# Graph-network kernel: first score tiles ahead of the normalised rows, score pace by opening steps, two more GAT steps masked on TensorE

### What is the reference?

```python
h = relu(layernorm(x)); x = x + L0(h)   # softmax(mask(h Ws (h Wt)^T)) @ (h Wc)
h = relu(layernorm(x)); x = x + L1(h)   # 4 heads of 32: softmax(mask(QK^T/sqrt(32))) @ V, then Wo, bo
h = relu(layernorm(x)); x = x + L2(h)   # x*gate+bias, W, layernorm, GAT attention, + residual, elu
h = relu(layernorm(x)); x = x + L3(h)   # GAT attention
# GAT: e[i,j] = leaky_relu(s1[i] + s2[j], 0.2); softmax over the neighbours j of i; @ h
```

### Which lines change?

- Layer 1, before its first step: the first two score tiles stand ahead of the second half's rows; the low parts of Q and K (first half) come behind those rows. The transposes of the second half and its keys are done by pairs of tiles. The copies of the high parts into the stacked operands no longer wait for the low parts.
- Layer 1's steps: no score tiles in a step that opens a unit, three in every other one, beginning two steps in.
- Layers 2 and 3, second half of the nodes: statistics by pairs of tiles, rows by ScalarE (negated, undone in the relu's scale), transposes, relu and (layer 2) values by pairs.
- Layers 2 and 3, steps 8 and 9: the mask comes in by TensorE and GpSimd has no part in them; three operations change places around step 10.

```diff
@@ -50,16 +50,18 @@
 LAG = 3
-S1_RATE = 2.5
-S1_LEAD = -2.5
+S1_PACE = 3
+S1_LEAD = -6
 WARM_UP = 56
...
 AW = 2 * (DH + 1)
-ACT_ROWS = ((2, 0),)
+ACT_ROWS = ((2, 0), (2, 1), (3, 1))
+BY_PAIRS = ((1, 1), (2, 1), (3, 1))
+STATS_BY_PAIRS = ((2, 1), (3, 1))
 DVE_MASK = ()
-FUSED = (0, 1)
+FUSED = (0, 1, 8, 9)
 Z_PLACES, P_PLACES = 12, 8
@@ -118,10 +120,10 @@
 
-    put(("QK", 1, 1, 0), ("QK", 1, 0, 0), ("LN", 1, 1), ("QL", 1, 1, 0), ("QL", 1, 0, 0), ("V", 1, 0), ("WARM", 9, 4))
-    put(("NR", 1, 1), ("T", 1, 1), ("BIAS", 0), *s1(1, 0, 0, 0), ("WARM", 2, 4), ("QK", 1, 1, 1), *s1(1, 0, 1, 0))
-    put(*s1(1, 0, 2, 0), *s1(1, 0, 3, 0), ("V", 1, 1), *s1(1, 0, 0, 1), *s1(1, 0, 1, 1), ("WARM", 3, 3), *s1(1, 0, 2, 1))
-    put(*s1(1, 0, 3, 1), ("WARM", 5, 3), ("M", 1, 0), ("QL", 1, 1, 1), ("VL", 1, 0), ("VL", 1, 1))
+    put(("QK", 1, 1, 0), ("QK", 1, 0, 0), ("LN", 1, 1), ("V", 1, 0), *s1(1, 0, 0, 0), *s1(1, 0, 1, 0), ("WARM", 7, 3))
+    put(("NR", 1, 1), ("TP", 1, 1, 0), ("TP", 1, 1, 1), ("BIAS", 0), ("QL", 1, 1, 0), ("QL", 1, 0, 0), *s1(1, 0, 2, 0))
+    put(("QK", 1, 1, 1), *s1(1, 0, 3, 0), ("V", 1, 1), *s1(1, 0, 0, 1), *s1(1, 0, 1, 1), ("WARM", 3, 3), *s1(1, 0, 2, 1))
+    put(*s1(1, 0, 3, 1), ("WARM", 4, 3), ("M", 1, 0), ("QL", 1, 1, 1), ("VL", 1, 0), ("VL", 1, 1))
     put(*s1(1, 1, 0, 0), *s1(1, 1, 1, 0), *s1(1, 1, 2, 0))
@@ -142,9 +144,9 @@
 
-        owed += S1_RATE
+        opens = s > LAG and (s - LAG) % HT == 0
+        owed = 0 if opens else min(owed, 0) + S1_PACE
         rows = []
-        opens = s > LAG and (s - LAG) % HT == 0
         if opens:
...
@@ -171,12 +173,13 @@
         if layer == 2:
-            put(("LN", 2, 1), ("WARM", 12), ("NR", 2, 1), ("T", 2, 1), ("WARM", 3), *g[0][0][2:], g[1][0][0], ("V", 2, 1))
+            put(("LN", 2, 1), ("WARM", 12), ("NR", 2, 1), ("TP", 2, 1, 0), ("TP", 2, 1, 1), ("WARM", 2), *g[0][0][2:], g[1][0][0],
+                ("VP", 1, 0), ("VP", 1, 1))
             put(("SC", 2, 1), ("SA", 2, 0), ("V2", 0), ("LN2", 1), *g[1][0][1:3], ("WARM", 13), ("SV", 2, 1), ("SB", 2, 1))
...
             put(("T", 3, 0), ("WARM", 9), ("ELU", 1), ("LN", 3, 1), ("NR", 3, 1), ("SC", 3, 0), ("V", 3, 0), ("SV", 3, 0))
-            put(("T", 3, 1), ("SB", 3, 0), ("VC", 3, 0), *g[0][0][0:3], ("WARM", 2), ("SC", 3, 1), ("SV", 3, 1), ("WARM", 1))
+            put(("TP", 3, 1, 0), ("TP", 3, 1, 1), ("SB", 3, 0), ("VC", 3, 0), *g[0][0][0:3], ("WARM", 2), ("SC", 3, 1), ("SV", 3, 1), ("WARM", 1))
             put(("SB", 3, 1), ("SA", 3, 0), g[0][0][3], ("V", 3, 1), *g[0][1], ("WARM", 2), ("C", 3, 0), g[1][0][0])
...
@@ -193,7 +196,7 @@
         ahead[8] = exponent(8) + exponent(9)
-        ahead[10] = [("DIV", layer, 0, 0), *exponent(10), ("DIV", layer, 0, 1), *exponent(11), *exponent(12)]
+        ahead[10] = [*exponent(10), ("DIV", layer, 0, 0), *exponent(11), ("DIV", layer, 0, 1), *exponent(12)]
         ahead[11] = [("POS", 0)] * (layer == 2) + exponent(13)
...
@@ -206,8 +209,8 @@
                 put(("CM", layer, 1), ("SA", layer, 1))
-            if s == T:
-                put(("CB", layer, 1))
+            if s == (T if layer == 2 else T + 1):
+                put(("CM", layer, T), ("CB", layer, 1), ("CM", layer, T + 1))
         put(("DIV", layer, 1, 0), ("DIV", layer, 1, 1))
...
@@ -225,7 +228,22 @@
 
-HELD_BANK = {("QK", 0, 1, 0): 3, ("QK", 0, 1, 1): 4, ("T", 1, 0): 5, ("T", 1, 1): 3, ("QK", 1, 1, 1): 4, ("V", 1, 0): 6,
+TURNED = [item for item in SCHEDULE if item[0] in ("T", "TP")]
+STATS = [item[1:] for item in SCHEDULE if item[0] == "LN"]
+
+
+def turned(layer, hf, pair=1):
+
+    return TURNED.index(("TP", layer, hf, pair) if (layer, hf) in BY_PAIRS else ("T", layer, hf)) + 1
+
+
+def counted(layer, hf, pair=1):
+
+    rows = STATS[:STATS.index((layer, hf)) + 1]
+    return sum(2 if x in STATS_BY_PAIRS else 1 for x in rows) - (1 - pair)
+
+
+HELD_BANK = {("QK", 1, 1, 0): 4, ("QK", 0, 1, 0): 3, ("QK", 0, 1, 1): 4, ("T", 1, 0): 5, ("TP", 1, 1, 0): 3, ("TP", 1, 1, 1): 7, ("QK", 1, 1, 1): 4, ("V", 1, 0): 6,
              ("V", 1, 1): 5, ("V", 0, 0): 5, ("QK", 0, 0, 1): 6,
...
@@ -504,14 +524,25 @@
 
+            def stack_high(i, hf, h):
+
+                sp.wait_ge(hi_ready, nth("QK", 1, i, hf))
+                rows, dst = slice(h * DH, (h + 1) * DH), (st_q, st_k)[i][h]
+                for n in (0, 1) if i == 0 else (0, 2):
+                    sp.dma_start(dst[n * DH:(n + 1) * DH, cols_of(hf)], high1[i][rows, cols_of(hf)])\
+                        .then_inc(st_in[i][h][hf], 16)
+
+            def stack_low(i, hf, h):
+
+                sp.wait_ge(qk_ready, nth("QL", 1, i, hf))
+                rows, dst = slice(h * DH, (h + 1) * DH), (st_q, st_k)[i][h]
+                n = 2 if i == 0 else 1
+                sp.dma_start(dst[n * DH:(n + 1) * DH, cols_of(hf)], low1[i][rows, cols_of(hf)])\
+                    .then_inc(st_in[i][h][hf], 16)
+
             def stack(i, hf, h):
-
-                sp.wait_ge(qk_ready, nth("QL", 1, i, hf))
-                high, low, dst = high1[i], low1[i], (st_q, st_k)[i]
-                rows = slice(h * DH, (h + 1) * DH)
-                for n, src in enumerate((high, high, low) if i == 0 else (high, low, high)):
-                    sp.dma_start(dst[h][n * DH:(n + 1) * DH, cols_of(hf)], src[rows, cols_of(hf)])\
-                        .then_inc(st_in[i][h][hf], 16)
+                stack_high(i, hf, h)
+                stack_low(i, hf, h)
 
...
@@ -524,11 +555,15 @@
                 sp.dma_start(st_k[h][S1_ROW1:S1_ROW1 + 1, :], k_b[DK:DK + 1, :]).then_inc(st_row, 16)
-            for h in range(2):
-                stack(1, 0, h)
-                stack(0, 0, h)
-            for h in range(2):
-                stack(1, 1, h)
+            stack_high(1, 0, 0)
+            stack_high(0, 0, 0)
+            stack_low(1, 0, 0)
+            stack_low(0, 0, 0)
+            stack_high(1, 1, 0)
+            stack(1, 0, 1)
+            stack_low(1, 1, 0)
+            stack(0, 0, 1)
+            stack(1, 1, 1)
             for h in range(2, HEADS):
...
@@ -559,14 +594,39 @@
 
+            def transpose_pair(layer, hf, pair):
+                bk = take("TP", layer, hf, pair)
+                for n in range(2):
+                    t = hf * HT + 2 * pair + n
+                    pe.wait_ge(ln_ready, HT * (nth("NR", layer, hf) - 1) + 2 * pair + n + 1)
+                    last = pe.transpose(bk[:, tile_cols(n)], hn[:, t], ident_f[:])
+                last.then_inc(wk_full, 1)
+
+            def project_pair(hf, pair):
+                bk = take("VP", hf, pair)
+                pe.wait_ge(h_ready, turned(2, hf, pair))
+                for n in range(2):
+                    last = pe.matmul(bk[:, tile_cols(n)], h_t[:, tile_cols(hf * HT + 2 * pair + n)], w_sb["v2"][:],
+                                     start=(n == 0), stop=(n == 1), skip_group_check=True)
+                last.then_inc(wk_full, 1)
+
             def project_qk(layer, i, hf):
...
                     pe.wait_ge(w_in[1], 16 * 5)
-                pe.wait_ge(h_ready, nth("T", layer, hf))
                 weight = w_sb[("q", "k")[i] + str(layer)]
+                if (i, hf) == (1, 1) and layer == 1:
+                    pe.wait_ge(qk_ready, nth("QL", 1, 1, 0))
+                    for pair in range(2):
+                        pe.wait_ge(h_ready, turned(1, 1, pair))
+                        at = slice(pair * 2 * P, (pair + 1) * 2 * P)
+                        last = pe.matmul(bk[:, at], weight[:], h_t[:, HALF + at.start:HALF + at.stop], start=(pair == 0),
+                                         stop=(pair == 1), skip_group_check=True)
+                    last.then_inc(wk_full, 1)
+                    return
+                pe.wait_ge(h_ready, turned(layer, hf))
                 pe.matmul(bk, weight[:], h_t[:, cols_of(hf)], start=True, stop=True).then_inc(wk_full, 1)
...
@@ -876,9 +941,10 @@
 
-                act.wait_ge(var_ready, nth("LN", layer, hf))
                 for n in range(HT):
                     t = hf * HT + n
+                    if n % 2 == 0:
+                        act.wait_ge(var_ready, counted(layer, hf, n // 2 if (layer, hf) in STATS_BY_PAIRS else 1))
                     act.activation(hn[:, t], x_sb[:, t], ACT.Identity, bias=mean_var[:, hf, n, 0:1], scale=-1.0)\
@@ -886,6 +952,12 @@
                 act.activation(h_t[:, cols_of(hf)], bk, ACT.Relu, scale=sign).then_inc(h_ready, 1)
+
+            def rectify_pair(layer, hf, pair):
+                bk = full("TP", layer, hf, pair)
+                at = hf * HALF + pair * 2 * P
+                act.activation(h_t[:, at:at + 2 * P], bk[:, 0:2 * P], ACT.Relu,
+                               scale=-1.0 if (layer, hf) in ACT_ROWS else 1.0).then_inc(h_ready, 1)
 
...
@@ -1024,13 +1098,16 @@
                 wait_rows(dve, layer, hf)
-                for n in range(HT):
-                    last = dve.bn_stats(stats[:, hf, n], x_sb[:, hf * HT + n])
-                last.then_inc(stat_s, 1)
```

(53 more changed lines are left out.)

### Where does the old version spend its time?

One profiled execution on the slowest core, in us unless ns is written; L12 is line 12 of the kernel. 1 busy time (PEld: TensorE's weight loads), 2 busy tenths in 40 slices (PEclk: granted clock), 3 DMA queues, 4 the chain that ended last, 5 costly groups with the idle time before them and its releaser, 6 DMA issues. The chain is left out here.

```text
span 219.9 us, 4989 instructions; the slowest of 8 cores (217.2 to 219.9 us)
## 1 busy us (share of the span) xinstructions
PE 192.6 (88%) x1735; PEld 128.2 (58%) x1735; DVE 173.4 (79%) x517; ACT 104.6 (48%) x157; POOL 124.2 (56%) x117
## 2 busy tenths in 40 slices
PE   6868989998999999989989999699998879878693
PEld 6635457768533444545546566457477766667683
DVE  3677995276879768797787787898898988999842
ACT  2264475433333545636444766241375733555361
POOL 4301255343270986897796399336578972038690
PEclk9996999999999999999999999999999999999998
DMA  4999200000021211100000000000000000000001
GB/s 129 276 333 261 34 0 3 3 0 3 12 55 31 58 48 49 45 0 3 3 1 3 0 3 0 3 0 4 0 0 0 3 0 0 6 0 0 24 27 48
DMA packets 8632, 8.08 MB, mean 37 GB/s; under 512 B 2208, under 2 KB 7584, under 8 KB 8608
## 3 DMA queue, kind: packets, MB, share of 16 engines
q1 hardware_dynamic: 8608, 7.76, 12.2%
HBM read 5.65 MB, written 0.52 MB: 28 GB/s over the span
## 5 line engine op out<-in xcount | busy, mean ns | idle before, releaser
L1423 POOL TENSOR_TENSOR p_lo<-p 128x1024 f16<-128x1024 f32 (+1 forms) x36 | 59.2, 1653 | 33.6 <-ACT p L927 33.3
L927 ACT ACTIVATE p<-bank 128x1024 f32<-128x1024 f32 (+1 forms) x48 | 42.3, 882 | 37.1 <-PE bank L652 23.1
L1459 POOL TENSOR_TENSOR p<-p,mask_t 128x512 f32<-128x512 f32 x28 | 32.4, 1180 | 15.7 <-DVE p L1298 15.3
L805 PE MATMUL bank<-v,adj_sb 128*128 128x129 f32 x256 | 35.6, 285 | 5.4 <-ACT adj_sb L947 4.7
L805 PEld LDWEIGHTS bank<-v,adj_sb 128*128 128x128 f32 x256 | 30.9, 191 | 9.8 <-issue 5.6
L1179 DVE CUSTOM_DVE_ANT_0 junk<-bank,mask_a 128x512 bf16<-128x512 f32 x40 | 26.3, 687 | 10.3 <-PE bank L610 8.5
L947 ACT ACTIVATE adj_sb<-p,s_col 128x512 f32<-128x512 f32 x32 | 23.1, 723 | 21.2 <-POOL p L1459 16.2
L1179 DVE CUSTOM_DVE_ANT_0 junk<-bank,mask_a,mx_half 128x512 bf16<-128x512 f32 x40 | 28.5, 748 | 4.7 <-PE bank L610 2.4
L651 PE MATMUL bank<-mask_t,ident_b 128*128 128x512 bf16 x64 | 24.3, 379 | 0.1
L652 PE MATMUL bank<-st_q,st_k 97*128 97x512 f16 x64 | 24.3, 379 | 0.0
L818 PE MATMUL bank<-mask_a,ident_b 128*128 128x512 bf16 x84 | 20.8, 379 | 0.0
(11 more groups left out here) (155 smaller groups left out, 371.9 us busy)
## 6 DMA issues: line engine op xcount, KB each, us to landing
adj_sb<-in_adj SPq DMA_DIRECT2D x8, 512.0 KB, 11.5
x_sb<-in_x SPq DMA_DIRECT2D x2, 256.0 KB, 3.1
st_k<-high SPq DMA_DIRECT2D x16, 32.0 KB, 1.9
st_q<-high SPq DMA_DIRECT2D x16, 32.0 KB, 1.9
out<-x_sb SPq DMA_DIRECT2D x4, 128.0 KB, 1.8
w_v<-in_v SPq DMA_DIRECT2D x4, 64.0 KB, 5.5
st_k<-low SPq DMA_DIRECT2D x8, 32.0 KB, 1.9
st_q<-low SPq DMA_DIRECT2D x8, 32.0 KB, 2.0
```

The costliest lines, as they stand in the source:

```text
L805: last = pe.matmul(bank[:, bk, col:col + VW], p_gat[:, gat_step(layer, s) % P_PLACES, tile_cols(n)], values[:, kt], start=first, stop=(kt ...
L927: act.activation(p32[:, at, 0:width], flat, ACT.Exp, scale=scale).then_inc(exp_done, 1)
L1423: pool.tensor_tensor(p_lo[:, at, cols], p32[:, at, cols], p_hi[:, at, cols], ALU.subtract)\
L1459: pool.tensor_tensor(at, at, mask_t[:, kt, cols_of(hf)], ALU.add).then_inc(zm_pool, 1)
```

### How fast was the old version?

| | |
|---|---|
| time, median of 3 runs | 220.41 us (220.13 to 220.72) |
| the profiled execution's own time | 221.67 us |
| its span, slowest core | 219.9 us (cores 217.2 to 219.9) |
| busy: TensorE | 192.6 us (88%) |
| busy: VectorE (DVE) | 173.4 us (79%) |
| busy: GpSimd (POOL) | 124.2 us (56%) |
| busy: ScalarE (ACT) | 104.6 us (48%) |
| granted TensorE clock, mean of a core | 0.989 to 1.000 |

### What did the forecast say?

The kernel was taken as one chain through four layers, without slack at the entrances of layers 1 and 2 and layer 3's end. Terms summed to 3.3 us, 2.6 taken: 217.8 us, range 216.3 to 219.7.

### Did it help?

Slower: a run takes 4.8% more time than it did.

| | before | after |
|---|---|---|
| time, median of 7 runs each | 220.58 us (220.03 to 221.34) | 231.64 us (231.25 to 236.74) |
| ratio | | 1.048 (95% interval 1.0437 to 1.0523) |
| spans of the 8 cores, profiled execution | 217.2 to 219.9 us | 220.8 to 229.5 us |
| busy TensorE, VectorE, GpSimd, ScalarE | 192.6, 173.4, 124.2, 104.6 us | 199.2, 171.3, 118.6, 107.6 us |

The kernel became slower by about 11 us; the forecast was 217.8 us.

A forecast was written before the change was run, and what follows sets the result against it.

The forecast's parts named there:

- Layer 1's steps: Layer 1's steps, a limit shared by TensorE, GpSimd and VectorE: one 2.28 us wait may shrink, gain 0.3 us.
- The other side: Withheld score tiles reach VectorE late, hit its low parts; six units wait 0.5 us each: 221.3 us; slower overall 0.06.
- Entrance of layer 1: Before layer 1's first step: 1.92 us of VectorE idle time go, rows come some 0.4 later; gain 1.4 us.
- Entrance of layer 2: Start of layer 2: row writing leaves VectorE, gated values come earlier, statistics and root take part back; gain 0.8 us.
- Layer 3's entrance: Start of layer 3: put at a gain of 0.2 us, without further reasoning.
- End of layer 3: End of layer 3: two of GpSimd's eight masks go (2.26 us), later exponents and divisions leave a gain of 0.4 us.
- Layer 2 after its first exponents: Layer 2, whose end VectorE sets: forecast to gain 0.2 us.

### Why was the prediction wrong?

The forecast was 217.8 us (216.3 to 219.7), faster; measured were 231.64 us beside 220.58.

The main cause is the new pace of layer 1's score tiles, through the two stops of TensorE that it makes and the clock that falls behind them: the pace alone on the kernel before took 229.19 us beside 221.23, and with the old pace put back into the changed kernel 222.96 us were left. The new pace withholds tiles from the first two steps and from steps that open a unit. VectorE idles early (1.47 us in the core whose clock held) and is late when its maxima are wanted, and TensorE stands still twice, for 1.66 us at about 74 us and for 2.78 us at about 126 us (0.35 and 0.51 us before). Behind these stops the granted clock fell from 1.0 to 0.5 for some 3 to 20 us in most cores, and the kernel's time is that of the slowest. With unread products filling the two stops, the waits unchanged, the kernel took 223.98 us beside 221.23: of a loss of 4.8%, 3.6 points, about 8 us, went with the clock (no fall was left in layer 1, and one core's instead of six cores' in layer 3), and 1.2 points, about 2.6 us, are left for the waits and the rest. Pace and entrance together cost more than one by one: the pace alone cost 2.7%, everything but the pace 0.6%. In the trace of the whole change the first stop is 1.66 us and the clock fell behind it in seven cores; with the pace alone it is 1.05 us, and the clock fell in four.

The Trainium skill, "TensorE: Matmul & The Clock Gate", Part 1, describes a clock gate with an idle level of 1.2 GHz and a busy one of 2.4 GHz, chosen by how busy the engine has been, and says that this watching is not aligned with the kernel's start. The traces agree with the first: stretches lie at 1.00 or 0.50 but for the ones that hold a switch. The second fits what is seen, that with the same stop of 1.66 us core 1 kept its clock while core 2 lost it, but no run here shows that this is the reason.

Step by step:

- **Layer 1's steps, forecast as a gain of 0.3 us.** This is the step that failed. The reasoning was that no work is removed and VectorE has slack there. Slack on average did not help, because TensorE waits for particular tiles at two points; in the core whose clock held these steps took 77.8 instead of 75.3 us, 2.5 us more. With the old pace put back they took 76.1 to 77.0 us in cores whose clock held, so about 0.8 to 1.7 of these 2.5 us are the pace's and the others come from the new entrance. And the forecast gave a TensorE stop only its own length. In this kernel it costs more. In the kernel before no stop of TensorE in layer 1's steps was longer than 0.93 us, in any core, and the clock held; unread products already stood around the maxima row of its second unit.
- **The other side, named at 221.3 us.** It said that withheld tiles reach VectorE late, collide with its low parts near the last units, and cost each of six units 0.5 us. (Six times 0.5 us on the forecast of 217.8 us make 220.8, not 221.3.) It had the mechanism right in part and the waits too small: it ends 0.9 us above the kernel before, where the changed kernel with the clock held up ended 2.6 us above it. It put a delay on each of six units, where the trace has two stops, and it lacked the clock, which is the larger term. On the kernel before with the new pace, giving GpSimd the low part that stood on VectorE ahead of the last tiles shortened the second stop from 3.35 to 1.75 us; the time went from 229.19 to 224.48 us, with intervals that overlap. I gave it far too little weight.
- **Entrance of layer 1, forecast as a gain of 1.4 us.** The first maxima did move ahead of the rows, but waits of 0.46, 0.48, 0.68 and 0.71 us between the tiles replaced those of 0.74 and 1.18 us, and the first step came 0.22 us later, in every core. The tiles that follow share TensorE, in its order, with the finer projections and the values, and the third tile stood there 0.87 us for the low parts that the change had moved behind the rows; I had counted VectorE alone. The entrance also shifts which bank each later item takes, and openings of units wait longer (0.96 and 0.92 us with the old pace). Entrance and this shift together cost about 2 us: 222.96 us with them, 220.43 us without; some of that may be the clock, which fell at layer 3's entrance in six cores with them and in two without.
- **Entrance of layer 2, forecast as a gain of 0.8 us.** In the core whose clock held, the gated values came 1.08 us earlier behind the addition that ends layer 1 (5.25 to 4.17 us), but the first exponents only 0.14 us (14.29 to 14.15 us). A small VectorE operation, which took 0.91 us instead of 0.17, took most of it back.
- **Layer 3's entrance, forecast as a gain of 0.2 us.** It became 0.37 us longer: the score columns now take the bank of the values and wait 0.96 us for ScalarE to read them. That stop, too, was followed by a clock fall in six of the eight cores.
- **End of layer 3, forecast as a gain of 0.4 us.** This held: from the last maxima to the first division of the last rows 12.16 us became 11.72, in the same core. Layer 2 after its first exponents gained 0.44 us (forecast 0.2). With the parts in layers 2 and 3 alone the kernel took 220.43 us beside 221.23, ratio 0.9968, where the forecast's terms for them add to 1.6 us (0.7%).

### What carries over to other kernels?

Where work is handed from one engine to another ahead of its use, look for the instruction that first needs each piece, and count the lead in instructions of the producer; an average of busy time says nothing about it. In a kernel whose TensorE clock holds at full speed, a new stop of TensorE of one or two microseconds can cost more than its length, by the clock behind it; look at the granted clock behind each stop, and compare the cores: a core whose clock held gives the price of the waits by itself. When items share rotating buffers, holding one item elsewhere or splitting one changes the partner of every later item, so list the partners of the critical ones before and after.

### What did the runs show of the hardware?

Behind a stop of 0.96 us in layer 3 the clock fell in two of eight cores, with layer 1 as before, and one of 1.66 us left it untouched in core 1. In the kernel before, stops of 1.02, 1.24 and 1.14 us in layer 3 left it untouched in every core; the longest, in core 1:

```profile
202.99 0.40 PE L788 MATMUL bank<-ident_h,c_col 128*128 128x128 f16 x4 [1.24 <-DVE c_col L1283]
```

The length of the stop by itself does not decide it. How long the clock stayed down differed as well, from about 3 to about 20 us behind the first stop; in the long case TensorE was counted busy for all of 75 to 96 us. Why some cores came back later is left open.

A VectorE operation on eight columns took 0.91 us instead of 0.17. After, core 1, timeline of VectorE and then of GpSimd:

```profile
151.55 0.91 DVE L1172 TENSOR_TENSOR s_col<-s_part,s_shift 128x8 f32<-128x8 f32 x1
```

```profile
151.17 1.27 POOL L1543 TENSOR_TENSOR v<-scaled,w_beta 128x512 f32<-128x512 f32 x1
```

It ended (152.46 us) when the GpSimd operation did (152.44 us). Before, GpSimd's operation ended at 149.72 us, as this one began (149.68 us). In all eight cores of this kernel, and of those with the parts in layers 2 and 3 alone, with the old pace, and with the stops filled, it took 0.90 or 0.91 us and ended within 0.03 us of GpSimd's; with the new pace alone, where it starts, as before, only as GpSimd's ends, it took 0.17 us in every core. The Trainium skill, "SBUF — State Buffer", section "Terms", calls the port pair that VectorE and GpSimd share an exclusive lock, held for a whole instruction; the two rows agree with it. So the 1.08 us won for the gated values moved this operation into GpSimd's, and 0.74 us were lost again.
